# A transformer layer with attention and a mixture of experts on one core: loads of the first batch, additions on GpSimd, expert weights and the last projection's splits rearranged

**Trace summary.** One profiled execution on the slowest core, in us unless ns is written; L12 is line 12 of the kernel. 1 busy time (PEld: TensorE's weight loads), 2 busy tenths in 40 slices (PEclk: granted clock), 3 DMA queues, 4 the chain that ended last, 5 costly groups with the idle time before them and its releaser, 6 DMA issues.

```text
span 2282.8 us, 37426 instructions
## 1 busy us (share of the span) xinstructions
PE 2173.5 (95%) x12572; PEld 1533.2 (67%) x12572; DVE 1470.8 (64%) x2788; ACT 1243.6 (54%) x2341; POOL 1112.3 (49%) x491
## 2 busy tenths in 40 slices
PE   5999999998899999999999999999888999999989
PEld 4877777776555555555555555555457999999967
DVE  4333333236777666667666766766348999999954
ACT  3222222221356565556646565566567999999932
POOL 2222121112157487585848768478833555545510
PEclk9999999998799999999999999999999999999999
DMA  7223332342401102111030101001048444444478
GB/s 221 100 92 102 102 106 79 115 125 56 98 20 38 39 20 52 29 29 38 21 70 20 39 20 38 11 6 46 19 146 230 79 77 79 77 79 78 78 200 261
DMA packets 117630, 178.91 MB, mean 78 GB/s; under 512 B 22880, under 2 KB 47456, under 8 KB 117120
## 3 DMA queue, kind: packets, MB, share of 16 engines
q1 hardware_dynamic: 94448, 130.61, 20.1%
q0 software_dynamic: 18448, 38.24, 9.5%
q10 hardware_dynamic: 4608, 8.39, 1.0%
HBM read 104.95 MB, written 71.70 MB: 77 GB/s over the span
## 4 chain that ended last, share of the span: by engine, by line
PE 62%; DVE 6%; POOL 3%; DMA 3%; SPq 1%; issue 1%; ACT 0%; ACTq 0%; POOLq 0%; DVEq 0%
PE p_sc L1340 12%; PE p_o L1355 11%; PE p_prep L1317 10%; PE p_yr L1650 6%; PE p_gr L1637 5%; PE p_ur L1637 5%; PE p_a L1719 4%; PE p_prep L1371 4%; POOL prob_sum L1150 2%; DVE chunk_max L1231 2%; DVE masked_scores L1234 2%; DMA weights<-in_L_ffn_w_down 2%; PE p_sc L1343 1%; PE p_xr L1484 1%; DVE masked_scores L1241 1%
## 5 line engine op out<-in xcount | busy, mean ns | idle before, releaser
L1150 POOL TENSOR_TENSOR prob_sum<-prob_sum,probs 128x2048 f32<-128x2048 f32 x144 | 660.6, 4587 | 322.5 <-ACT probs L1198 311.0
L1198 ACT ACTIVATE probs<-p_sc 128x512 f32<-128x512 f32 (+3 forms) x1184 | 566.1, 531 | 449.4 <-PE p_sc L1340 249.5
L1231 DVE TENSOR_REDUCE chunk_max<-p_prep 128x1 f32<-128x1024 f32 x256 | 304.4, 1216 | 86.5 <-PE p_prep L1317 86.3
L1234 DVE CUSTOM_DVE_ANT_0 masked_scores<-p_prep,masked_tail 128x640 f32<-128x640 f32 (+3 forms) x256 | 253.2, 1019 | 95.0 <-PE p_prep L1317 94.9
L1355 PE MATMUL p_o<-probs,v_all 128*32 128x512 f32 (+3 forms) x2368 | 276.3, 539 | 0.4 <-ACT probs L1198 0.4
L1500 POOL DMA_INDIRECT y_scratch<-ye,slot_token_and_weight x71 | 138.2, 1947 | 237.9 <-ACT ye L1574 237.9
L1584 DVE TENSOR_TENSOR gu_lr<-weights,gu_hr 128x704 fp32r<-128x704 f32 x284 | 240.5, 888 | 12.5 <-ACT gu_hr L1529 8.2
L1340 PE MATMUL p_sc<-q_rest,k_early 98*128 98x512 f32 (+3 forms) x608 | 224.2, 402 | 2.9 <-DMA q_rest<-max_T 2.9
L1340 PE MATMUL p_sc<-q_rest,k_other 98*128 98x512 f32 (+3 forms) x608 | 221.3, 405 | 2.1 <-ACT probs L1198 1.4
L1529 ACT ACTIVATE gu_hr<-weights 128x704 fp32r x284 | 208.2, 784 | 12.1 <-issue 4.6
L1317 PE MATMUL p_prep<-k_early,q_rest 96*128 96x512 f32 (+2 forms) x608 | 190.5, 398 | 23.2 <-DVE chunk_max L1231 12.0
(11 more groups left out here) (214 smaller groups left out, 4321.2 us busy)
## 6 DMA issues: line engine op xcount, KB each, us to landing
q_rest<-q_columns_scratch SPq DMA_DIRECT2D x84, 256.0 KB, 4.6
xs<-in_L_attn_x SPq DMA_DIRECT2D x8, 1024.0 KB, 8.0
xn_scratch<-xn SPq DMA_DIRECT2D x8, 1024.0 KB, 5.5
q_columns_scratch<-qT_h SPq DMA_DIRECT2D x32, 256.0 KB, 2.0
q_columns_scratch<-qT_l SPq DMA_DIRECT2D x32, 256.0 KB, 2.0
xr<-in_L_attn_x SPq DMA_DIRECT2D x32, 256.0 KB, 2.9
y_scratch<-y_sb SPq DMA_DIRECT2D x32, 256.0 KB, 2.0
attention_scratch<-o_sb SPq DMA_DIRECT2D x32, 256.0 KB, 5.0
```

The costliest lines, as they stand in the source:

```text
L1150: pool.tensor_tensor(prob_sum[:, b % 2], prob_sum[:, b % 2], probs_of(g), ALU.add).then_inc(added, 1)
L1198: act.activation(probs_of(g)[:, h_, q0:QB], p_sc[:, n % SC_BANKS, q0:QB], ACT.Exp, scale=SCALE).then_inc(exp_done, 1)
L1231: dve.tensor_reduce(chunk_max[:, b % 2, at:at + 1], bank, AX.X, ALU.max).then_inc(x_read, 1)
L1234: dve.tensor_tensor_reduce(out=masked_scores[:, n % 2, 0:cols], in0=bank[:, 0:cols], in1=mask[:, 2 * QB - cols:2 * QB], scale=1.0, scalar= ...
```

**Old kernel.**

| | us |
|---|---|
| median of 3 runs | 2287.49 (2284.86 to 2289.85) |
| the profiled execution, its own time | 2284.61 |
| its span | 2282.8 |
| TensorE busy | 2173.5 (95%) |
| VectorE busy | 1470.8 (64%) |
| ScalarE busy | 1243.6 (54%) |
| GpSimd busy | 1112.3 (49%) |
| mean granted TensorE clock | 0.984 of full speed |

**Computes.**

```python
x = L0_attn_x                                    # (2, 2048, 512) float32
xn = layernorm(x)
# attention: 16 heads of 32, 2 key/value heads, causal
Q, K, V = xn @ Wq + bq, xn @ Wk + bk, xn @ Wv + bv
scores = einsum('bqkgd,bskd->bkgqs', Qg, K) / sqrt(32);  scores = where(causal, -inf, scores)
attn = softmax(scores);  a = einsum('bkgqs,bskd->bqkgd', attn, V) @ Wo + bo
# mixture of experts: 8 experts of width 352, top 2 of each token, and one shared expert of width 704
comb = top-2 weights of softmax(xn @ gate_w)
routed = sum over experts of comb * ((silu(xn @ w_gate[e]) * (xn @ w_up[e])) @ w_down[e])
shared = (silu(xn @ sw_gate) * (xn @ sw_up)) @ sw_down
out = x + a + routed + shared
```

**Patch.** Four parts. (1) The first batch's x is loaded in four transfers, one a tile, each with its own semaphore; the store of the normalised first batch and the load of the second x batch move in the queue from the front to behind the loads of the shared expert's down weights, of which the first two pieces move ahead to the second group of queries. (2) GpSimd adds steps 1 to 1, 4, 7 and 10 of the blocks `qb` 0 to 3 (before: none, 1 to 2, 1 to 6, 1 to 10), one less in the last unit's first block; `sums` multiplies the rest. Step 0 of `qb` 0 is now written to `prob_sum` directly. The load of the slot table and the first two gathers move from the last unit's first block to its third; the plan that spreads the pieces over steps takes its time of `sums` from the columns. (3) Each of the four transfers of an expert's weights (experts 2 to 7) waits for the one before of the same parity. (4) The splits of attention rows have four buffers and run three tiles ahead, where they had two and ran one ahead.

```diff
-                load_x(0)
+                for t in range(TB):
+                    sp.dma_start(xs[:, t, :], xt[t]).then_inc(x_first[t], 16)
...
-                store_xn(0)
-                load_x(1)
                 for i in range(BATCHES):
                     for g in range(GROUPS):
...
+                        if i == 0 and g == 1:
+                            load_down(0, 4)
...
                     if i == 0:
-                        load_down()
+                        load_down(4, SC)
                     load_xr(TB * i)
                     load_xr(TB * i + 1)
+                    if i == 0:
+                        store_xn(0)
+                        load_x(1)
...
                 def statistics(i, t):
-                    if t == 0:
-                        dve.wait_ge(x_loaded, 16 * (i + 1))
+                    if i == 0:
+                        dve.wait_ge(x_first[t], 16)
+                    elif t == 0:
+                        dve.wait_ge(x_loaded, 16 * i)
...
             for g in range(NG):
-                if full(g) and head_of_block(g):
+                if head_of_block(g):
                     continue
...
+            ADDED_UP_TO = (1, 4, 7, 10)
+            def by_gpsimd(g):
+                _, qb, kt = place(g)
+                return 0 < kt <= ADDED_UP_TO[qb] - (block_of(g) == LAST_UNIT)
...
-                if full(g) and full(g + 1) and not head_of_block(g):
+                if by_gpsimd(g):
...
-                return t + (3.5 if end_of_block(g) else 0.0)
+                return t + (summed_columns(block_of(g)) * 4 / 2400 if end_of_block(g) else 0.0)
...
-                    pool.tensor_tensor(prob_sum[:, b % 2], prob_sum[:, b % 2], probs_of(g), ALU.add
+                    total, q0 = prob_sum[:, b % 2], q_first(g)
+                    pool.tensor_tensor(total[:, :, q0:QB], total[:, :, q0:QB], probs_of(g)[:, :, q0:QB], ALU.add
...
-                    if g == block_start(LAST_UNIT) + 2:
+                    if g == block_start(LAST_UNIT + 2):
                         pool.wait_ge(scattered, 16 * len(scatters))
                         pool.dma_start(slot[:]...)
-                    if g == block_start(LAST_UNIT) + 6:
+                    if g == block_start(LAST_UNIT + 2) + 4:
                         pool.wait_ge(slots_loaded, 16)
                         gather(pool, 0)
                         gather(pool, 1)
...
-                    for g in range(last - 5 if more else last - 4, last):
+                    if total_first:
+                        total()
+                    for g in apart:      # the block's steps that GpSimd does not add
...
-                if e > 1:
-                    sp.wait_ge(landed, 16 * W_DMAS * (e // 2) + e % 2)
+                for n, (dst, src) in enumerate(pieces):
+                    if e > 1:
+                        sp.wait_ge(landed, 16 * (W_DMAS * (e // 2) + n) + e % 2)
+                    sp.dma_start(dst, src).then_inc(landed, 16)
...
-            at_h, at_l = sb("at_h", [P, 2, GROUPS, P], F32R), sb("at_l", [P, 2, GROUPS, P], F32R)
+            at_h, at_l = sb("at_h", [P, IN_RING, GROUPS, P], F32R), sb("at_l", [P, IN_RING, GROUPS, P], F32R)
...
-                wait(act, a_done, t - 1)
+                wait(act, a_done, t - IN_RING + 1)
...
-                lower(0)
+                for t in range(IN_RING - 1):
+                    lower(t)
                 for t in range(TILES):
-                    if t + 1 < TILES:
-                        lower(t + 1)
+                    if t + IN_RING - 1 < TILES:
+                        lower(t + IN_RING - 1)
```

More of the change, by code:

```diff
@@ L178, in layer_kernel @@
             x_loaded, ln_step, xn_done, xn_stored = sem("x_loaded"), sem("ln_step"), sem("xn_done"), sem("xn_stored")
+            x_first = [sem(f"x_first{t}") for t in range(TB)]
             xT_done, xTh_done, xTl_done = sem("xT_done"), sem("xTh_done"), sem("xTl_done")
@@ L242, in _, with load_down @@
                                       ((LAST_GU + S_REST, GU), sw_up[rows, FULL * P:HS])])
-                def load_down():
-                    for c in range(0, SC, 2):
+                def load_down(first, end):
+                    for c in range(first, end, 2):
                         parts = [((0, D), sw_down[c * P:(c + 1) * P, :])]
@@ L926, in layer_kernel @@
             TAKEN_AT = {g: n for n, g in OWNER.items()}
+            LAST_UNIT = len(BLOCKS) - NQB
+            ADDED_UP_TO = (1, 4, 7, 10)
+            def by_gpsimd(g):
+                _, qb, kt = place(g)
+                return 0 < kt <= ADDED_UP_TO[qb] - (block_of(g) == LAST_UNIT)
             ADDED_BY, adds = {}, 0
             for g in range(NG):
-                if full(g) and full(g + 1) and not head_of_block(g):
+                if by_gpsimd(g):
                     adds += 1
@@ L969, in vector_time, with summed_apart, summed_columns @@
                 return (P * (2 * qt + 3) + 2 * 230) / 960
+            def summed_apart(b):
+                return [g for g in range(block_start(b) + 1, block_start(b + 1)) if g not in ADDED_BY]
+            def summed_columns(b):
+                return QB + sum(QB - q_first(g) for g in summed_apart(b))
             def main_time(g):
@@ L1065, in layer_kernel @@
             assert all(done_at[b] < block_start(b) - 1 for b in range(1, len(BLOCKS)))
-            LAST_UNIT = len(BLOCKS) - NQB
             def attention_sync(sp):
@@ L1365, in sums, with total @@
                     bank = p_prep[:, n % 2]
-                    last = block_start(b + 1)
-                    more = full(block_start(b))
-                    for g in range(last - 5 if more else last - 4, last):
+                    apart = summed_apart(b)
+                    total_first = q_first(apart[0]) > 0
+                    def total():
+                        pe.wait_ge(added, adds_of(b))
+                        for h_ in range(HG):
+                            ins = pe.matmul(bank[h_ * DH:(h_ + 1) * DH, 0:QB], ones[:], prob_sum[:, b % 2, h_, :],
+                                            start=total_first, stop=not total_first)
+                        return ins
+                    if total_first:
+                        total()
+                    for g in apart:
                         q0 = q_first(g)
@@ L1371, in sums @@
                             ins = pe.matmul(bank[h_ * DH:(h_ + 1) * DH, q0:QB], ones[:],
[L1372 to L1378, removed]
+                                            probs_of(g)[:, h_, q0:QB], start=(g == apart[0] and not total_first),
+                                            stop=(g == apart[-1] and total_first))
+                    if not total_first:
+                        ins = total()
                     ins.then_inc(x_made, 1)
@@ L1457, in load_expert @@
                 landed = w_loaded[e % 2]
-                if e > 1:
-                    sp.wait_ge(landed, 16 * W_DMAS * (e // 2) + e % 2)
[L1460 to L1466, removed]
+                pieces = [(w_gu[:, e, :, 0, :], w_gate[e].rearrange("(k p) n -> p k n", p=P)),
+                          (w_gu[:, e, :, 1, :], w_up[e].rearrange("(k p) n -> p k n", p=P)),
+                          (w_dn[:, e, 0:HC - 1, :], w_down[e, 0:(HC - 1) * P, :].rearrange("(k p) n -> p k n", p=P)),
+                          (w_dn[0:H_REST, e, HC - 1, :], w_down[e, (HC - 1) * P:H, :])]
+                for n, (dst, src) in enumerate(pieces):
+                    if e > 1:
+                        sp.wait_ge(landed, 16 * (W_DMAS * (e // 2) + n) + e % 2)
+                    sp.dma_start(dst, src).then_inc(landed, 16)
             def gather(pool, t):
@@ L1662, in layer_kernel @@
             sb("pad_to_rows", [P, (W_GU + HC * D) * E + 2 * W_GU + H + 2 * HC * D + 2 * D + 2 * HC * P + HC * P
-                               + GROUPS * D - 2 * GROUPS * D - 2 * GROUPS * 2 * P - 2 * IN_RING * D])
+                               + GROUPS * D - 2 * GROUPS * D - 2 * GROUPS * IN_RING * P - 2 * IN_RING * D])
             at = sb("at", [P, IN_RING, GROUPS, P])
@@ L1684, in upper @@
                 act.wait_ge(at_loaded[t % IN_RING], 16 * (t // IN_RING + 1))
-                wait(act, a_done, t - 1)
+                wait(act, a_done, t - IN_RING + 1)
                 if t == 0:
                     act.wait_ge(dn_lo, HC * SLOT_TILES)
-                act.activation(at_h[:, t % 2], at[:, t % IN_RING], ACT.Copy).then_inc(at_hi, 1)
+                act.activation(at_h[:, t % IN_RING], at[:, t % IN_RING], ACT.Copy).then_inc(at_hi, 1)
             def load_at(sp, t):
@@ L1718, in combine_tensor @@
                         for j, (a_, w_) in enumerate(((at_h, wo_h), (at_h, wo_l), (at_l, wo_h))):
-                            ins = pe.matmul(p_a[t % BANKS][:], a_[:, t % 2, g, :], w_[:, g, :],
+                            ins = pe.matmul(p_a[t % BANKS][:], a_[:, t % IN_RING, g, :], w_[:, g, :],
                                             start=(g == 0 and j == 0), stop=(g == GROUPS - 1 and j == 2))
@@ L1725, in lower @@
```

(8 more changed lines are left out.)

**Estimate beforehand.** The prediction took TensorE to bound the attention stage. Its terms, 20 + 4 + 6 + 2 + 4 = 36 us, were taken as 34, giving 2253 us, with 8 chances in 10 between 2241 and 2270.

**Effect.** The kernel now needs 1.5% less time.

| | before | after |
|---|---|---|
| median, us | 2287.78 (4 runs, 2284.86 to 2289.85) | 2251.94 (4 runs, 2249.05 to 2263.57) |
| ratio after to before | | 0.9849, 95% interval 0.9829 to 0.9868 |
| profiled execution, its own time / span | 2284.61 / 2282.8 | 2263.57 / 2261.8 |
| mean granted clock in it | 0.984 | 0.978 |

The change makes the kernel 36 us faster by the medians, 35 us by the ratio. The profiled execution after is the longest of its four, by 9 to 15 us, and the one before is the shortest of its four, so the two traces differ by 21 us only.

A forecast was written before the change was run, and what follows sets the result against it.

The forecast's parts named there:

- the five terms: Savings summed to 36 us: products with ones 20, last unit 4, start 6, expert stage 2, last stage 4.
- the last stage: Last projection: TensorE's 4.8 us wait for the split, behind the first addition of `y_in` in VectorE's order, goes; 4 us.
- The products with ones: Attention: 1920 columns fewer a unit, 3.2 us, 25 us over the units; counted as 20 because waits for `chunk_max` may grow.
- in the last unit 4: Attention's last unit: one addition less, slot load and gathers later remove most of `sums`' 5.7 us wait for GpSimd; 4 us.
- GpSimd late for the products with ones in every unit: Attention: 4.59 us additions outlast 3.4 us steps and hold ScalarE up; 5 us a unit lost, 2292 us; slower: 0.03.
- The start: Kernel start: down weights loaded earlier give 5 us of TensorE's 8.0 us activation wait, first statistics another 1; 6 us.
- The expert stage: Experts: the gathers' 4.4 us of TensorE waits beside the weight loads fall by about 2 us.

**Why the prediction was right in the sum and off in its terms.**

The forecast was 36 us less as a sum, 34 as the likeliest case, 2253 us; 2251.94 us was measured. The main cause of the gain is the attention stage: with its part of the change alone the kernel took 2259.28 us against 2286.94 (ratio 0.9868, 30 us), and with GpSimd's additions and the shorter products with ones alone 2261.85 against 2290.25 (ratio 0.9879, 28 us). But of the five terms the last stage had the wrong sign, three were too small and one a little too large; that they met in the sum is luck.

**The products with ones, 25 us of TensorE time, counted as 20; in the last unit 4.** Attention runs in eight units, and the products with ones sum the probabilities of each block of a unit. The mechanism and the price were right. Units with an undisturbed clock fell from 136.0 us to 132.8 with the additions and shorter products alone, just the 3.2 us worked out from 1920 columns at 1.68 ns, and to 131.9 with the new plan that spreads the row maxima's pieces over the steps. The 5 us taken off for more waits on VectorE's row maxima were wrong: the largest group of these waits was 20.3 us before, 20.2 with the additions and 17.3 with the plan as well. In the last unit TensorE's wait for GpSimd's sums fell from 5.4 to 2.3 us, 3 us instead of 4. The reason given, one addition less and the slot load and the gathers moved behind, was half right: the wait behind the first block went, but with the slot load and the gathers left there it went too, so moving them did nothing for it; and the 2.3 us are a new wait, behind the second block, where GpSimd adds one step more than before. In place of 24 us the part gave 30.

**GpSimd late for the products with ones in every unit, the strongest way to a slower kernel.** It did not come. Its idle time ahead of the additions halved, from 322.5 to 145.7 us, and TensorE waited for it once, 2.3 us. An addition of 4.59 us is longer than a step of 3.3 to 3.4 us, but a block has steps that GpSimd does not add, and there it catches up: 132.7 of the 145.7 us idle ended when ScalarE's next probabilities came. The Trainium skill, "GPSIMD Engine Reference", section "Performance versus the Vector engine", gives 4497 ns for an addition of 2048 float32. The traces have 4587 ns before and 4590 after, 2% more.

**The start, 6 us.** The forecast was 5 us of TensorE's 8.0 us wait for an activation, by loading the down weights earlier, and 1 from earlier statistics. The direction was right, the size too small: with this part alone the kernel took 2278.09 us against 2286.94, 10 us less by the ratio, and its trace has the last batch 12.6 us earlier. Three things were mis-sized. The stores of the queries were not in the sum: behind a store and a load of 1 MB each they took 8 to 9 us to land instead of 2.7, held ScalarE's third query activation (38.9 us instead of 30.9) and cost TensorE 1.5 us, and moved everything behind it in the queue, the down weights too. With only this store and load moved back in the queue the kernel took 2280.46 us against 2290.25, 8 us less by the ratio. The clock was not in it: after its idle time TensorE's granted clock was 0.64 and 0.84 in 50 to 60 and 60 to 70 us, and with the waits gone it is 1.00. And 1 us from x in four transfers was counted that did not come: the normalisation of the first tile began at 12.15 us before and at 12.27 after. The Trainium skill, "DMA: Bandwidth & Descriptors", section "Queues, rings and completion order", says that each DMA engine takes its descriptors in the order of the ring. The landing of the query stores, 8.2 us behind the large transfers and 2.7 us without them, agrees.

**The expert stage, 2 us.** From the last sums to the first product of the last projection the three kernels whose weight transfers wait for one another take 494.5, 495.9 and 495.0 us in their traces, the five without 498.0 to 501.1: 4.3 us between the means. TensorE's waits for the gathers are 4.4 to 5.4 us in the five and 1.0 to 1.9 in the three, which is most of it. One of the five has the gathers later as well and still waits 5.0 us, so the waits between the weight transfers are left as the reason. This part was not run alone.

**The last stage, 4 us less: the step that failed.** Each of its 32 tiles of attention rows is loaded, split into an upper part by ScalarE and a lower part by VectorE, multiplied by TensorE, and VectorE adds `y_in`. The forecast took off TensorE's one wait of 4.8 us for a split, by splitting three tiles ahead. In the two traces the stage took 12.4 us more, 110.1 us against 97.7. The reason given, that the wait stood in VectorE's order behind the first addition of `y_in`, was true of that wait; what was not followed is the same order once it is turned round. VectorE now does the split of tile t+3 ahead of the addition of tile t. The load of tile t+3 stands in the queue behind `y_in` of tile t+2, which waits for the addition of tile t-2. So addition t waits for a load that waits for addition t-2: two tiles a round, and a round takes 6.49 us (load 4.12, upper part 0.64, lower part and addition 1.3, issue 0.4), 3.25 us a tile where TensorE went at 2.78. With the splits put back to one tile ahead the stage took 97.6 us (96.8 to 98.7 in all six kernels that split one ahead); with the splits three ahead and only the row loads issued one place earlier in the queue, 93.4 us. The second shows the loop, since nothing but the order changed, and the 4 us that the forecast had expected. By whole times the splits' cost is not resolved: the kernel took 2247.8 us with them put back and 2244.66 with the row loads earlier, against 2251.94, and the intervals overlap.

**What hid this in the sum.** From the forecast's terms to those of the runs, in us saved: attention 24 to 30, start 6 to 10 (both from whole times), experts 2 to 4, last stage 4 to -12 (both from traces). That makes 36 and 32; measured are 35 to 36. The loss in the last stage was met by gains elsewhere that the forecast had too small.

**What to carry to other kernels.**

Before letting an engine work further ahead, write down what each transfer's issue waits for, in the queue's order as well as by its semaphore: if the early work stands in front of the late work on an in-order engine, and the early work's load stands behind a transfer that the late work frees, the lead has become a loop, and its round divided by the tiles it spans must be below the busiest engine's time a tile. Work taken off the bounding engine can be counted in full when the trace shows that its other waits stay short, and where an engine with idle time takes it over in an order that lets it catch up. A large transfer whose result is needed late costs by its place in the queue: look at the time to landing of the small ones behind it.

**What the runs showed of the hardware that was not expected.**

TensorE's clock fell within attention although the engine was hardly idle, and not in every unit of one execution. In the changed kernel (busy times, clock, DMA share, GB/s):

```profile
860.00:865.00 5.00, 4.16 (x26) 2.90 (x26) 4.13 (x7) 1.78 (x5) 4.86 (x2) 1.00 0.51 113
865.00:870.00 5.00, 5.00 (x26) 3.60 (x29) 3.27 (x6) 2.90 (x6) 4.86 (x2) 0.59 1.00 223
870.00:875.00 5.00, 5.00 (x52) 1.59 (x48) 0.36 (x1) 0.05 (x1) 2.83 (x3) 0.73 0.09 32
```

Ahead of it TensorE had stood 0.84 us of 5; then part of the stretch ran at the lower of the two levels, 1.2 instead of 2.4 GHz, and the products with ones right behind, 3.01 us elsewhere, took 3.72. The same place of the next unit, with 0.85 us of idle time in 997 to 1002, kept the full clock. A unit took 131.9 us where the clock held and 133.5 to 136.6 where it fell. With the splits put back five units in a row held it, with the attention part alone it fell in three of six. The kernel before had no such fall between 640 and 1600 us in its trace, but the changed attention is not needed for one: with only the first batch's loads reordered the clock fell in two places there, at 1367 and at 1507 us. The four executions of the changed kernel have mean granted clocks of 0.978 (2263.57 us), 0.980 (2254.46), 0.983 (2249.42) and 0.982 (2249.05), so the spread goes with the clock; only the first of them was traced. What decides whether the clock falls in a unit stays open.
